# A decoder layer on one core: the cross-attention value copy and two normalisations change engine

**Profile.** One profiled execution on the slowest core, in us unless ns is written; L12 is line 12 of the kernel. 1 busy time (PEld: TensorE's weight loads), 2 busy tenths in 40 slices (PEclk: granted clock), 3 DMA queues, 4 the chain that ended last, 5 costly groups with the idle time before them and its releaser, 6 DMA issues. The chain is left out here.

```text
span 1820.5 us, 34982 instructions
## 1 busy us (share of the span) xinstructions
PE 1601.0 (88%) x12306; PEld 1269.6 (70%) x12306; DVE 957.4 (53%) x2176; ACT 723.9 (40%) x1355; POOL 961.0 (53%) x1206
## 2 busy tenths in 40 slices
PE   4799999988877777776699987999999999999997
PEld 2355555554444444443588877999999999999997
DVE  5799999887888898886543331111121111112111
ACT  2477777766655555554233321111111111111111
POOL 5676666653355565555777742444444434444443
PEclk9899999999988888888799998999999999999999
DMA  6333333336545444342221115777777777777774
GB/s 180 97 111 100 106 106 107 106 118 187 150 126 123 124 145 125 111 116 64 78 47 47 28 32 177 244 242 244 250 264 258 243 238 244 248 251 260 252 243 131
DMA packets 107992, 287.75 MB, mean 158 GB/s; under 512 B 28356, under 2 KB 84868, under 8 KB 93412
## 3 DMA queue, kind: packets, MB, share of 16 engines
q1 hardware_dynamic: 81252, 262.51, 43.1%
q0 software_dynamic: 26624, 23.76, 7.9%
HBM read 234.90 MB, written 49.82 MB: 156 GB/s over the span
## 5 line engine op out<-in xcount | busy, mean ns | idle before, releaser
L657 ACT ACTIVATE ex<-bank 128x512 f32<-128x512 f32 x512 | 301.3, 597 | 234.7 <-PE bank L516 231.1
L1451 DVE TENSOR_TENSOR gTe<-bank,sge 128x480 f32<-128x480 f32 x128 | 84.1, 657 | 585.2 <-ACT sge L1427 585.2
L1339 POOL DMA_INDIRECT out<-yse,idx x128 | 184.9, 1445 | 377.4 <-DVE yse L1442 316.0
L787 DVE TENSOR_REDUCE nm<-bank 128x2 f32<-128x512 f32 x512 | 343.9, 683 | 65.9 <-PE bank L479 64.3
L479 PE MATMUL bank<-kT,qT 99*128 99x256 bf16 x1024 | 209.8, 288 | 111.9 <-DVE nm L787 103.0
L479 PEld LDWEIGHTS bank<-kT,qT 99*128 99x128 bf16 x1024 | 76.9, 100 | 267.6 <-DVE nm L787 151.7
L1382 PE MATMUL bank<-xgT,ew 128*128 128x160 f32 x1536 | 224.9, 304 | 15.5 <-DMA ew<-in_ew 14.7
L1427 ACT ACTIVATE sge<-bank 128x480 f32<-128x480 f32 x128 | 73.1, 571 | 404.3 <-PE bank L1382 404.3
L1382 PEld LDWEIGHTS bank<-xgT,ew 128*128 128x128 f32 x1536 | 214.3, 193 | 20.7 <-issue 18.9
L1382 PE MATMUL bank<-xgT,arena 128*128 128x160 f32 x1536 | 220.3, 300 | 2.4 <-DMA arena<-in_ew 1.9
L1382 PEld LDWEIGHTS bank<-xgT,arena 128*128 128x128 f32 x1536 | 211.0, 190 | 4.6 <-issue 3.9
(11 more groups left out here) (168 smaller groups left out, 2466.4 us busy)
## 6 DMA issues: line engine op xcount, KB each, us to landing
ew<-in_ew SPq DMA_DIRECT2D x32, 2304.0 KB, 8.9
arena<-in_ew SPq DMA_DIRECT2D x32, 2304.0 KB, 8.8
stk<-stg SPq DMA_DIRECT2D x96, 256.0 KB
qT<-stk SPq DMA_DIRECT2D x96, 256.0 KB
kT<-stk SPq DMA_DIRECT2D x96, 256.0 KB
cx<-in_ctx SPq DMA_DIRECT2D x16, 512.0 KB, 3.9
rows<-row SPq DMA_DIRECT2D x16, 320.0 KB, 2.6
xt_dram<-xnT SPq DMA_DIRECT2D x16, 256.0 KB, 2.9
```

The costliest lines, as they stand in the source:

```text
L657: a.activation(ex[:, h % (2 * G), :], bank[2 + h % 2][:], ACT.Exp, scale=float(D) ** -0.5)\
L787: v.tensor_reduce(nm[:, :, h], bank[h % 2][:].rearrange("p (t n) -> p t n", t=T), AX, ALU.max, negate=True).then_inc(max_found, 1)
L1339: pl.indirect_dma_start(out=y, out_offset=bass.IndirectOffsetOnAxis(ap=idx[k][:, c:c + 1].bitcast(U32), axis=0), in_=yse[par][:, c, :], in ...
L1451: v.tensor_tensor(gTe[par][:, half * HALF:(half + 1) * HALF], bank[2 * half][:, 0:HALF], sge[half][:], ALU.mult).then_inc(e_gated, 1)
```

**Timings so far.**

| what | value |
|---|---|
| time, median of 3 | 1817.84 us |
| profiled execution, its own time | 1822.22 us |
| its span | 1820.5 us |
| busy over the span: PE, DVE, ACT, POOL | 88%, 53%, 40%, 53% |
| VectorE busy in 550 to 650 us | 86.49 of 100 us |
| TensorE busy in 550 to 650 us | 75.31 of 100 us |
| ScalarE busy in 550 to 650 us | 56.07 of 100 us |
| shared expert and experts, 1090 to 1820 us, TensorE busy | 687.47 of 730 us |

**Computes.**

```python
def _layernorm(x, axis=-1, eps=1e-05):
    m = jnp.mean(x, axis=axis, keepdims=True)
    v = jnp.var(x, axis=axis, keepdims=True)
    return (x - m) / jnp.sqrt(v + eps)
...
    x = x + _L0_attn_ref(_layernorm(x, axis=-1), ...)
    x = x + _L0_xattn_ref(ctx_2048, _layernorm(x, axis=-1), L0_xattn_b, itok_Bx1_68_817)
    x = x + _L0_ffn_ref(_layernorm(x, axis=-1), ...)
...
# in the cross-attention, 16 heads of 16 channels
        k_mem, v_mem = jnp.split(memory, 2, axis=2)
        Q = _split_heads(query, NUM_HEADS) * dh ** (-0.5)
        logits = jnp.einsum('bhqd,bhkd->bhqk', Q, Kh) + b
        weights = jax.nn.softmax(logits, axis=-1)
        out = jnp.einsum('bhqk,bhkd->bhqd', weights, Vh)
# in the routing, on x normalised
        gates = jax.nn.softmax(x @ wg.T, axis=-1)
        w_topk, idx_topk = jax.lax.top_k(gates, TOPK)
```

**Modification.** In cross-attention items, and for the routing rows made from them, three pieces of work go from VectorE to ScalarE: the copy of the values into the padded tile, the normalisation of the query, and the normalisation of the routing row. VectorE computed (x - mean) * rstd; ScalarE computes rstd * x + shift, so VectorE makes the negated mean and GpSimd multiplies it by rstd, a small operation each, for both normalisations. The value copy goes two steps earlier. Routing's stages from the turn of the row on lie one step later, and the pipeline is one step longer.

```diff
-SCATTER = ADDED + 27
+SCATTER = ADDED + 28
...
-        R_STATS, R_AGGR, R_ROOT, R_NORM, R_TURN, R_COPY, ... = (ADDED + d for d in (1, 2, 3, 5, 10, 11, 13, 14, 15, 17, 18, 22, 23, 25))
+            ADDED + d for d in (1, 2, 3, 5, 11, 12, 14, 15, 16, 18, 19, 23, 24, 26))
...
 # ScalarE, ahead of the exponential of the step
+                    if (i := at(n, VALUES - 2, B, ITEMS)) is not None:
+                        eng.wait_ge(in_ctx[i % 2], ctx_count(i - B))
+                        reach(eng, summed, QUARTETS * (i - VA + 1))
+                        a.activation(va[i % VA][:, :, :, 0:D], cx[i % 2][:, :, C:2 * C].rearrange("p t (h d) -> p t h d", d=D),
+                                     ACT.Copy).then_inc(ctx_valued, 1)
+                    if (i := at(n, NORM[1], B, ITEMS)) is not None:
+                        eng.wait_ge(rooted, i + 1)
+                        xn_free(eng, i)
+                        for tt in range(T):
+                            a.activation(placed(xn[:, tt, :]), slots(rows_of(xrow(i - B), tt)), ACT.Identity,
+                                         scale=rstd[:, tt:tt + 1], bias=shift[:, tt:tt + 1]).then_inc(ctx_normed, 1)
+                    if (i := at(n, R_NORM, B, ITEMS)) is not None:
+                        b = i - B
+                        reach(eng, rows_st[b % 2], 16 * (b // 2))
+                        eng.wait_ge(route_rooted, b + 1)
+                        for tt in range(T):
+                            a.activation(row[b % 2][:, tt, 0:C], rows_of(xrow(b), tt), ACT.Identity,
+                                         scale=rstd3[:, tt:tt + 1], bias=shift3[:, tt:tt + 1]).then_inc(row_normed, 1)
...
 # VectorE
-                    if t == R_NORM:
-                        reach(eng, rows_st[b % 2], 16 * (b // 2))
-                        eng.wait_ge(route_rooted, b + 1)
-                        ln_norm([rows_of(xr, tt) for tt in range(T)], mv3, rstd3, [rw[:, tt, 0:C] for tt in range(T)],
-                                RN.sem)
+                        v.tensor_scalar(minus3[:], mv3[:, :, 0], -1.0, None, ALU.mult).then_inc(RN.sem, 1)
...
-                    if (i := at(n, VALUES, 0, ITEMS)) is not None:
+                    if (i := at(n, VALUES, 0, B)) is not None:
                         value(i)
...
+                        if i >= B:
+                            v.tensor_scalar(minus[:], mv[:, :, 0], -1.0, None, ALU.mult).then_inc(mean_turned, 1)
...
-                    if (i := prepared(n, NORM)) is not None:
+                    if (i := at(n, NORM[0], 0, B)) is not None:
                         norm(i)
...
 # GpSimd
                             pl.tensor_tensor(rstd[:], root[:], keyed[:, i - B:i - B + 1].to_broadcast([P, T]), ALU.mult)\
-                                .then_inc(rooted, 1)
+                                .then_inc(cross_keyed, 1)
+                            eng.wait_ge(cross_keyed, i - B + 1)
+                            eng.wait_ge(mean_turned, i - B + 1)
+                            pl.tensor_tensor(shift[:], minus[:], rstd[:], ALU.mult).then_inc(rooted, 1)
...
-                        pl.tensor_tensor(rstd3[:], veps3[:], mhalf[:], ALU.pow).then_inc(route_rooted, 1)
+                        reach(eng, row_normed, 2 * (i - B))
+                        pl.tensor_tensor(rstd3[:], veps3[:], mhalf[:], ALU.pow).then_inc(route_pow, 1)
+                        eng.wait_ge(route_pow, i - B + 1)
+                        pl.tensor_tensor(shift3[:], minus3[:], rstd3[:], ALU.mult).then_inc(route_rooted, 1)
```

More of the change, by code:

```diff
@@ L200, in decoder_layer @@
         veps3 = asb("veps3", [P, T])
+        minus, minus3, shift, shift3 = (asb(n, [P, T]) for n in ("minus", "minus3", "shift", "shift3"))
         x3T = xnT
@@ L260, in decoder_layer @@
         m_route = sem("m_route")
-        route_rooted = sem("route_rooted")
-        RN = Steps(sem("route_norm"), "stats0 stats1 aggr0 aggr1 veps xn0 xn1")
+        ctx_valued, ctx_normed, row_normed, mean_turned = (sem(n) for n in ("ctx_valued", "ctx_normed", "row_normed", "mean_turned"))
+        route_rooted, route_pow, cross_keyed = sem("route_rooted"), sem("route_pow"), sem("cross_keyed")
+        RN = Steps(sem("route_norm"), "stats0 stats1 aggr0 aggr1 minus veps")
         RD = Steps(sem("route_dve"), "top_logit esum_inv gates top0 top1 "
@@ L333, in decoder_layer @@
         R_STATS, R_AGGR, R_ROOT, R_NORM, R_TURN, R_COPY, R_LOGITS, R_MAX, R_EXP, R_GATES, R_CHOSEN, R_RANK, R_FITS, R_INDEX = (
-            ADDED + d for d in (1, 2, 3, 5, 10, 11, 13, 14, 15, 17, 18, 22, 23, 25))
+            ADDED + d for d in (1, 2, 3, 5, 11, 12, 14, 15, 16, 18, 19, 23, 24, 26))
         def prepared(n, lags):
@@ L429, in load_ctx @@
                     if b >= 2:
-                        eng.wait_ge(valued, B + b - 1)
+                        eng.wait_ge(ctx_valued, b - 1)
                         eng.wait_ge(rest_made, 2 * (B + b - 2) + 1)
@@ L436, in store @@
                     RD.wait(eng, "weights", b)
+                    eng.wait_ge(row_normed, 2 * b + 2)
                     eng.dma_start(rows[b * N:(b + 1) * N, :].rearrange("(t p) c -> p t c", p=P), row[b % 2][:])\
@@ L521, in sum_values @@
                     if tt == 0:
-                        eng.wait_ge(valued, i + 1)
+                        if i < B:
+                            eng.wait_ge(valued, i + 1)
+                        else:
+                            eng.wait_ge(ctx_valued, i - B + 1)
                         eng.wait_ge(exp_done, H * i + G * q + G)
@@ L620, in _ @@
                         b = i - B
-                        RN.wait(eng, "xn1", b)
+                        eng.wait_ge(row_normed, 2 * b + 2)
                         eng.wait_ge(vT_copied, B)
@@ L670, in split_hi @@
                     else:
-                        eng.wait_ge(normed, 2 * i + 2)
+                        eng.wait_ge(ctx_normed, 2 * (i - B) + 2)
                     reach(eng, turned, 3 * (i - 1) + 1)
@@ L802, in norm @@
                     xr = xrow(i % B)
[L803 to L807, removed]
+                    ln_norm([rows_of(xr, tt) for tt in range(T)], mv, rstd, [xn[:, tt, :] for tt in range(T)], normed)
                 def value(i):
                     reach(eng, summed, QUARTETS * (i - VA + 1))
[L811 to L818, removed]
+                    eng.wait_ge(v_copied, i + 1)
+                    v.tensor_copy(va[i % VA][:, :, :, 0:D], vTs[:].rearrange("p t (h d) -> p t h d", d=D))\
+                        .then_inc(valued, 1)
                 def route(b, t):
@@ L949, in _ @@
                                                    lep[:, k, 0:N - 1], ALU.mult, ALU.add).then_inc(lep_after, 1)
-                    for t in (R_STATS, R_AGGR, R_NORM, R_MAX, R_GATES, R_CHOSEN, R_FITS, R_INDEX):
+                    for t in (R_STATS, R_AGGR, R_MAX, R_GATES, R_CHOSEN, R_FITS, R_INDEX):
                         if (i := at(n, t, B, ITEMS)) is not None:
@@ L1004, in _ @@
                         eng.wait_ge(veps_done, i + 1)
-                        reach(eng, normed, 2 * i)
+                        reach(eng, normed, 2 * min(i, B))
+                        reach(eng, ctx_normed, 2 * (i - B))
                         if i < B:
```

**Estimate beforehand.** VectorE was taken to set the pace in cross-attention, with TensorE waiting on its maxima. From 1818 us, 51 us saved by the move and 1 us added at the pipeline's end gave 1768 us, range 1742 to 1800.

**Effect.** The edit saved 2.6% of the run time.

The changed kernel takes 1769.2 us (median of 4 runs, 1766.18 to 1770.14) against 1817.18 us for the kernel before. The ratio is 0.9735, with a 95% interval from 0.9718 to 0.9751: 45 to 51 us saved, 48.0 by the medians. The profiled execution of after spans 1768.1 us, that of before 1820.5.

The account below looks back on a forecast made before the run.

Parts of the forecast that it names:

- the later routing steps: End of the pipeline: with GpSimd's two small products, routing's later stages were to cost about 1 us.
- The term for the move: Cross-attention: taking three pieces off VectorE was to save about 3.2 us per item, 51 us in all.
- VectorE's net relief: Cross-attention: 5.27 us per item leave VectorE, two small operations come; net 4.9 us per item, 78 us over 16 items.
- The reason given for counting only two thirds: Cross-attention: handing over through two banks, TensorE's own work ends last once VectorE is light; about 51 of 78 us count.
- The clock: Cross-attention: a busier TensorE could be granted more than the 0.88 clock, lifting the gain; no size given.
- TensorE waits for VectorE: Cross-attention: TensorE's scores wait on VectorE's maxima for 53.1 us of a 240 us stretch.
- the five operations: Cross-attention: ScalarE takes on five operations per item in time it waits for TensorE; its share stays below VectorE's.
- the way to a slower kernel: ScalarE: new operations waiting for GpSimd's late root delay exponential and TensorE; 2 us per item added, 1850 us; slower: 0.05.

**Why the prediction was right, and where its steps were wrong.**

The predicted 1768 us was 1.2 us from the measured 1769.2, inside the range of 1742 to 1800. That it came so close is luck: the sum was right through two errors that cancelled.

- **The main cause was missed.** The prediction counted the later routing steps as a cost of about 1 us at the pipeline's end. It is the largest part of the gain: with routing's later stages one step later, and nothing else changed, the kernel took 1787.76 us, ratio 0.9846 (0.9798 to 0.9894) to the kernel before, which is 28 us of the 48. Before, VectorE's query normalisation and routing's slot chain lay in the same step ahead of its maxima, and TensorE stood 2.12 us there in the item looked at; a step later the chain runs beside TensorE's scores and turns, and the two steps in question take 1.91 us in place of 3.63. The end did not pay for it: from the last maxima to the shared expert it is 42.2 us, before 42.8.
- **The term for the move was too large.** The prediction took 4.9 us per item off VectorE and let two thirds of it count, 51 us. The move of the three pieces with the old schedule took 1791.0 us, ratio 0.9869: 24 us saved (16 to 32 by the interval). On top of the whole new schedule it gives 16: the schedule alone took 1784.55 us, ratio 0.9824, against 0.9735 with both.
- **VectorE's net relief was too large as well.** Durations of before were taken as the work's own. The copy's 1.891 us and a row half's 1.196 us were mostly waiting for GpSimd: with GpSimd's four subtractions of an item cut from 128x512 to 128x16 the copy takes 0.636 us and the row half 0.420. A wait need not leave with the operation that shows it. After the change the casts went from 0.413 to 0.958 us and the addition to X from 0.411 to 0.663; with the same cut in the changed kernel they are at 0.430 and 0.416.
- **The reason given for counting only two thirds held in some steps and left out a second loss.** The prediction said that TensorE's own work would end last in the lightened steps. In the steps behind the copy and around the row it did: TensorE stood there for 0.6 us per item before and not at all with the move and the old schedule. But VectorE was relieved by less than was taken off it: in the changed kernel 2.0 us per item came back as waiting for GpSimd, 2.9 with the old schedule, and TensorE still waits 34.4 us in 240 for the maxima.
- **The clock did not lift the gain.** A busier TensorE might have been granted more than 0.88; it was granted 0.86 in 550 to 650 us. In the items looked at it falls, in both kernels, to the lower of its two levels (1.2 and 2.4 GHz) behind steps in which TensorE stood still: in the kernel before TensorE stood 1.60 and 1.65 us in two steps (640.50 to 645.54 us) and was granted 0.50 of full speed from 647.96 to 650.79 us; in the kernel after it stood 1.77 and 1.15 us in two (642.63 to 647.21 us) and was granted 0.50 from 647.21 to 652.02 us.
- **What held:** that TensorE waits for VectorE, 53.1 us of 240 before, and gains where VectorE's work no longer stands ahead of its maxima; that ScalarE takes the five operations without making TensorE wait for the exponentials (0.3 us of 240, while ScalarE still waits 62.1 us for TensorE); and that the way to a slower kernel, a ScalarE held up by GpSimd's root, stays small: ScalarE waited 1.8 us in 240 us for it.

How move and schedule share the gain is only partly settled. By the times alone they could add up within their intervals; the time of an item (3.6 us less with both, where the schedule alone gives 2.3 and the move alone 1.7) says that they overlap a little. Which of routing's stages carries how much of the 28 us was not tried one by one.

**What to carry to other kernels.**

Where engines run one list of steps and hand over through two buffers, an engine's total per item can mislead: ask which of its pieces lie in the same step ahead of the hand-over, and what the other engine has to do in that step. Price a lag that moves as carefully as work that moves. And an operation that lasts far longer than its like elsewhere in the same kernel, as the copy's 1.891 us against 0.417 in another step, may be waiting; moving it away can hand the wait to the next one in line, so price it at its short duration.

**What the runs showed of the hardware that was not expected.**

Some VectorE operations that meet GpSimd's 1.16 us subtractions wait for them, however small they are: a 128x2 operation of 0.168 us took 1.464 us with the new schedule alone. Others do not: the row maxima, begun inside a subtraction, took their usual 0.68 us. And an operation that waits need not get its turn between two GpSimd operations that follow closely: a 128x128 operation of 0.221 us took 2.50 us, through two subtractions and the root between them, when the routing row was back on VectorE. The value copy, moved to a quiet step, fell from 1.891 to 0.417 us, and the kernel's time did not change measurably (ratio 0.9986, 0.9967 to 1.0006). ScalarE's copy of the same 128x512 values took 0.643 us, longer than VectorE's 0.417 in the quiet step, and its normalisation of the query, which reads and writes with strides, took 0.806 us for 128x256 where that of the contiguous routing row took 0.591.
